# Fifteen buffers for a first pass, and expert products one quarter of a tile earlier, with three silu and two output buffers

**Profile.** The page is one execution under the profiler, slowest core; times in us unless marked ns, Lnnn a source line. Parts: engine busy times, 40 slices in busy tenths (PEclk is TensorE's granted clock), DMA queues, the critical chain, the costliest instruction groups (busy, mean ns, idle before and its releaser), DMA issues.

```text
span 1024.1 us, 17778 instructions; the slowest of 8 cores (982.3 to 1024.1 us)
## 1 busy us (share of the span) xinstructions
PE 877.2 (86%) x5871; PEld 539.4 (53%) x5871; DVE 789.7 (77%) x1090; ACT 520.5 (51%) x897; POOL 370.7 (36%) x348
## 2 busy tenths in 40 slices
PE   5955769967999989987999989787998998999984
PEld 1211334645666656655666656455655665666641
DVE  5734139166999979977999987678897997999984
ACT  0000122366666747654766665446565765676650
POOL 2324200201454444444444444343544443433321
PEclk9987889989999999989999998989999998999998
DMA  8999994854799999999999999999999999999951
GB/s 225 280 218 242 175 221 84 163 84 83 138 186 187 180 189 175 198 182 187 196 169 188 184 186 184 180 187 183 193 185 189 186 175 193 189 160 181 169 106 52
DMA packets 36602, 180.10 MB, mean 176 GB/s; under 512 B 7456, under 2 KB 7584, under 8 KB 22048
## 3 DMA queue, kind: packets, MB, share of 16 engines
q0 software_dynamic: 31184, 161.51, 85.5%
q1 hardware_dynamic: 5328, 17.46, 5.9%
HBM read 327.83 MB, written 16.78 MB: 337 GB/s over the span
## 4 chain that ended last, share of the span: by engine, by line
DMA 35%; DVE 22%; issue 19%; PE 15%; ACT 5%; POOL 2%; DVEq 1%; ACTq 0%; SPq 0%; POOLq 0%
DMA xb<-x,idx 19%; DMA ew<-ew,idx 11%; DMA xb<-x 5%; DVE work L965 5%; DVE work L1007 5%; DVE work L950 4%; ACT work L686 4%; PE E_ps L599 3%; DVE work L973 3%; PE K_ps L494 2%; PE Q_ps L494 2%; DVE retT L987 2%; PE V_ps L494 1%; PE K_ps L450 1%; PE O_ps L536 1%
## 5 line engine op out<-in xcount | busy, mean ns | idle before, releaser
L599 PE MATMUL E_ps<-ew,xnT 128*128 128x512 bf16 x1024 | 245.7, 392 | 42.2 <-DMA ew<-ew,idx 41.2
L680 ACT ACTIVATE work<-work 128x1024 f32<-128x1024 f32 x64 | 67.7, 1058 | 240.2 <-DVE work L1007 240.2
L599 PEld LDWEIGHTS E_ps<-ew,xnT 128*128 128x128 bf16 x1024 | 101.2, 100 | 161.1 <-issue 62.7
L965 DVE TENSOR_TENSOR_SCAN work<-mask,work 128x1024 f32<-128x1024 bf16 x64 | 146.8, 2293 | 4.6
L346 POOL DMA_INDIRECT ew<-ew,idx x64 | 90.1, 1408 | 142.7 <-PE E_ps L599 127.0
L360 POOL DMA_INDIRECT out<-yb,idx x64 | 74.0, 1156 | 178.3 <-DVE yb L1037 170.1
L578 PE MATMUL K_ps<-xnT,wck_sb 128*128 128x256 bf16 x1024 | 134.4, 289 | 1.3 <-ACT work L653 1.3
L536 PE MATMUL O_ps<-wo_sb,retT 128*128 128x512 bf16 x512 | 121.5, 380 | 8.6 <-DVE yb L1025 8.4
L578 PE MATMUL Q_ps<-xnT,wcq_sb 128*128 128x256 bf16 x1024 | 128.6, 281 | 0.0
L578 PE MATMUL V_ps<-xnT,wv_sb 128*128 128x256 bf16 x1024 | 123.8, 275 | 0.0
L661 ACT ACTIVATE work<-work,psc 128x256 f32<-128x256 f32 x256 | 116.2, 500 | 12.7 <-ACT work L653 1.1
(11 more groups left out here) (163 smaller groups left out, 1054.8 us busy)
## 6 DMA issues: line engine op xcount, KB each, us to landing
xb<-x SPq DMA_DIRECT2D x32, 512.0 KB, 6.6
ew<-wo POOLq DMA_DIRECT2D x6, 512.0 KB, 6.0
ew<-wkp POOLq DMA_DIRECT2D x2, 1024.0 KB, 15.5
wcq_sb<-wk POOLq DMA_DIRECT2D x4, 512.0 KB, 7.5
ew<-wqp POOLq DMA_DIRECT2D x2, 1024.0 KB
work<-wq POOLq DMA_DIRECT2D x4, 512.0 KB, 30.3
wv_sb<-wv POOLq DMA_DIRECT2D x1, 2048.0 KB, 42.7
ew<-ew,idx POOLq DMA_INDIRECT x128
```

The source lines that it names most:

```text
L599: i = t.matmul(E_ps[:, :], xnT_of(hc // 4, j, h), ew[q][:, j * 512:(j + 1) * 512], start=(q < 4 and j == 0), stop=(q >= 4 and j == NJ - 1))
L965: at_a = own.inc(v.tensor_tensor_scan(out=w1, data0=mask[:], data1=w1, initial=0.0, op0=ALU.mult, op1=ALU.add))
```

**Starting point.**

| what | before |
|---|---|
| median of 3 runs | 1023.55 us (1020.25 to 1027.04) |
| the profiled execution, its own time | 1025.99 us |
| its span in the profile, slowest core (6) | 1024.1 us |
| spans of the eight cores | 982.3 to 1024.1 us |
| mean granted clock of TensorE, core 6 | 0.940 |
| TensorE matmuls, busy | 877.2 us, 86% |
| VectorE | 789.7 us, 77% |
| ScalarE | 520.5 us, 51% |
| GpSimd | 370.7 us, 36% |
| chain that ended last | DMA 35%, VectorE 22%, issue 19%, TensorE 15% |
| DMA | 180.10 MB, mean 176 GB/s |

**Task.**

```python
xn = layernorm(x)
# attention branch
key, value, query = xn @ Wk.T + bk, xn @ Wv.T + bv, xn @ Wq.T + bq
kp = tanh(key @ Wkp.T + bkp) * phase_scale
qp = tanh(query @ Wqp.T + bqp) * phase_scale
mr = cumsum(value * cos(kp)) within chunks of 64 rows   # mi with sin
ret = (mr * cos(qp) + mi * sin(qp)) / sqrt(D)
s = xn + layernorm(ret, ln_g, ln_b) @ Wo.T + bo
# expert branch: for each chunk of 128 rows of xn
proj = chunk.mean(rows) @ hyperplanes                   # 6 values
e1 = the expert whose bits are proj > 0                 # 64 experts
e2 = e1 with the weakest bit flipped
f = 0.5 * (chunk @ W[e1] + chunk @ W[e2])
out = x + s * silu(f)
```

**Modification.** The first pass gets fifteen buffers: the seven of x and eight in the places of the weights wv and wo, which are loaded or written later. The loads of wkp and wk are issued four and two chunks later; those of wo no longer wait for the end of the sums, and two of its eight blocks move from x buffers to `xnT`. Wqp, wq and wv are loaded after the first two gathers of x, ahead of the others. The transposes of the first tile move from the first fold into the second, and VectorE sums ln_g times Wo before it normalizes the first x rows. The expert product of half chunk hc runs in step hc + 2 in place of hc + 3, with three buffers for silu (`NG`) and two for output (`NY`). The core of the diff:

```diff
 NX = 7
+NXP = 15
 NSL = 7
 LAST = NSTEP + 5
-ELAG = 3
-NG = 2
-NY = 3
+ELAG = 2
+NG = 3
+NY = 2
...
         wo_f = [ew[k][:, h * 2048:(h + 1) * 2048].bitcast(F32)
-                for k in (2, 3, 6) for h in range(2)] + [xb[k][:] for k in (5, 6)]
+                for k in (2, 3, 6) for h in range(2)] + [xnT[k][:].bitcast(F32) for k in (1, 2)]
...
+        xp = [b[:] for b in xb] + [W[nm][:, k * 2048:(k + 1) * 2048].bitcast(F32)
+                                   for nm in ("wv", "wo") for k in range(4)]
...
             for c in range(NC):
-                if c >= NX:
-                    s.wait_ge(p_emb, c - NX + 1)
-                s.dma_start(out=xb[c % NX][:],
-                            in_=x_h[c * 128:(c + 1) * 128, :]).then_inc(d_x[c % NX], 16)
+                if c >= NXP:
+                    s.wait_ge(p_emb, c - NXP + 1)
+                s.dma_start(out=xp[c % NXP],
+                            in_=x_h[c * 128:(c + 1) * 128, :]).then_inc(d_x[c % NXP], 16)
...
                 row_stats(c)
-                if 22 <= c < 24:
-                    half_of_phase("wkp", 4, c - 22)
-                if 26 <= c < 30:
-                    quarter(wk_sb, "wk", d_wk, c - 26)
-            g.wait_ge(p_emb, NC)
+                if 26 <= c < 28:
+                    half_of_phase("wkp", 4, c - 26)
+                elif c >= 28:
+                    quarter(wk_sb, "wk", d_wk, c - 28)
             for j in range(NJ):
                 g.dma_start(out=wo_f[j], in_=wo_h[j * 128:(j + 1) * 128, :]).then_inc(d_wo, 16)
-            for hh in range(2):
-                half_of_phase("wqp", 0, hh)
-            for q in range(4):
-                quarter(wq_sb, "wq", d_wq, q)
...
             g.wait_ge(v_idx, 1)
-            for p in range(5):
+            gather_x(0)
+            gather_x(1)
+            for hh in range(2):
+                half_of_phase("wqp", 0, hh)
+            for q in range(4):
+                quarter(wq_sb, "wq", d_wq, q)
+            g.dma_start(out=W["wv"][:], in_=w_h["wv"]).then_inc(d_w["wv"], 16)
+            for p in range(2, NX):
                 gather_x(p)
-            g.dma_start(out=W["wv"][:], in_=w_h["wv"]).then_inc(d_w["wv"], 16)
             g.wait_ge(p_fold, 16)
             gather_other(0)
             gather_other(1)
             g.wait_ge(v_wo, 16)
             g.wait_ge(v_accb, 1)
-            gather_x(5)
-            gather_other(2)
-            gather_hub(2)
-            gather_x(6)
             g.wait_ge(p_fold, 32)
             gather_hub(0)
             gather_hub(1)
+            gather_hub(2)
+            gather_other(2)
             gather_hub(3)
...
             def fold(w, wp, wn, landed):
...
-                    if w == 0 and m in (6, 10):
-                        transposes((m - 6) // 2)
-                        transposes((m - 6) // 2 + 1)
...
+                    if w == 1 and m in (5, 9):
+
+                        t.wait_ge(v_bcol, 1)
+                        transposes((m - 5) // 2)
+                        transposes((m - 5) // 2 + 1)
...
             bias_row_out(0)
             bias_col_out(0)
+            wo_acc(yb[:, 0:D], C_G, v_accg)
+            bias_row_out(1)
             for G in range(5):
                 xn_half(G)
-            wo_acc(yb[:, 0:D], C_G, v_accg)
-            wo_acc(gb[:], C_B, v_accb)
-            bias_row_out(1)
+            wo_acc(gb[:, 0:D], C_B, v_accb)
             wo_centred()
             bias_col_out(1)
             out_bias()
```

More of the change, by code:

```diff
@@ L155, in build_program @@
         d_wo = sem("d_wo")
-        d_x = [sem(f"d_x{k}") for k in range(NX)]
+        d_x = [sem(f"d_x{k}") for k in range(NXP)]
         d_ew = [sem(f"d_ew{k}") for k in range(NSL)]
@@ L444, in bias_cols, with row_sums, fold @@
                 i.then_inc(p_bcol, 1)
-            for c in range(NC):
+            def row_sums(c):
                 t.wait_ge(g_rstd, c + 1)
-                for half, bank in ((0, K_ps), (1, Q_ps)):
+                for half, bank in ((0, E_ps), (1, O_ps)):
                     i = t.matmul(bank[0:32, :], zst[:, c * 32:(c + 1) * 32],
-                                 xb[c % NX][:, half * 512:half * 512 + 512],
+                                 xp[c % NXP][:, half * 512:half * 512 + 512],
                                  start=(c == 0), stop=(c == NC - 1))
                 i.then_inc(p_emb, 1)
+            def fold(w, wp, wn, landed):
+                for m in range(16):
+                    q = 16 * w + m
+                    if q >= 3:
+                        t.wait_ge(a_fold, q - 2)
+                    d0, half = m // 2, m % 2
+                    if m % 4 == 0:
+                        t.wait_ge(landed[m // 4], 16)
+                    for j in range(NJ):
+                        i = t.matmul(fold_bank[q % 3][:, :],
+                                     wn[:, d0 * D + j * 128:d0 * D + (j + 1) * 128],
+                                     wp(j, half * 512, half * 512 + 512),
+                                     start=(j == 0), stop=(j == NJ - 1))
+                    i.then_inc(p_fold, 1)
+                    if w == 1 and m in (5, 9):
+                        t.wait_ge(v_bcol, 1)
+                        transposes((m - 5) // 2)
+                        transposes((m - 5) // 2 + 1)
+            for c in range(NC):
+                row_sums(c)
             t.wait_ge(v_nat, 1)
-            t.matmul(V_ps[0][0:32, 0:1], murs_n, ones_f[:, 0:1], start=True, stop=True)
+            t.matmul(V_ps[1][0:32, 384:385], murs_n, ones_f[:, 0:1], start=True, stop=True)
             t.wait_ge(d_id, 16)
@@ L504, in tensor_program @@
             bias_cols(0)
-            t.wait_ge(v_bcol, 1)
             fold(0, wkp_sb, wk_sb, d_wk)
+            t.wait_ge(d_w["wqp"], 32)
+            t.wait_ge(v_row, 2)
+            bias_rows(1, wqp_sb)
             t.wait_ge(v_accg, 1)
@@ L511, in tensor_program @@
                          start=True, stop=True).then_inc(p_cm, 1)
-            t.wait_ge(d_w["wqp"], 32)
-            bias_rows(1, wqp_sb)
             fold(1, wqp_sb, wq_sb, d_wq)
@@ L612, in evict @@
                 s.wait_ge(p_T, G + 1)
+                if G == 4:
+                    s.wait_ge(v_wo, 16)
+                    s.wait_ge(v_accb, 1)
                 if tt >= 3:
@@ L627, in scalar_program @@
                     in_=fold_bank[q % 3][:, :], func=AF.Copy).then_inc(a_fold, 1)
-                if q in (5, 9):
-                    evict((q - 5) // 2)
-                    evict((q - 5) // 2 + 1)
+                if q in (21, 25):
+                    evict((q - 21) // 2)
+                    evict((q - 21) // 2 + 1)
             for n in range(LAST):
@@ L692, in bn_halves @@
             def bn_halves(c):
-                v.wait_ge(d_x[c % NX], 16 * (c // NX + 1))
+                v.wait_ge(d_x[c % NXP], 16 * (c // NXP + 1))
                 if c >= 2:
@@ L698, in bn_halves @@
                         out=bst[:, (c % 2) * 12 + k * 6:(c % 2) * 12 + k * 6 + 6],
-                        in_=xb[c % NX][:, k * 512:k * 512 + 512]))
+                        in_=xp[c % NXP][:, k * 512:k * 512 + 512]))
                 return at
@@ L726, in gate_and_order @@
                 v.wait_ge(p_nat, 1)
-                own.inc(v.tensor_copy(out=msum, in_=V_ps[0][0:32, 0:1]))
+                own.inc(v.tensor_copy(out=msum, in_=V_ps[1][0:32, 384:385]))
                 own.inc(v.tensor_copy(out=natT, in_=V_ps[1][0:32, 0:384]))
                 own.wait()
-                for half, bank in ((0, K_ps), (1, Q_ps)):
+                for half, bank in ((0, E_ps), (1, O_ps)):
                     own.tell(v.tensor_scalar(out=emb[:, half * 512:half * 512 + 512],
```

**Effect.** Faster: a run takes 0.64% less time than it did.

The changed kernel took 1019.15 us (median of 14 runs) against 1026.68 us for the kernel before, timed beside it. The ratio is 0.9936, with a 95% interval of 0.9912 to 0.9959: faster by 0.6%, about 6.6 us, where 1003 us had been forecast.

The account below looks back on a forecast made before the run. The prediction took the order of arrivals to bound the kernel before the loop and full DMA engines in it. From 1023.5 us it took 18 (start) and 11.5 (earlier expert products), added 9 (output buffers): 1003 us, range 984 to 1024.

Parts of the forecast that it names:

- The fold of the key weights: Before the loop: its transposes wait for gathered x rows behind wo, wqp and wq; VectorE's 19.27 us stall leaves the path.
- step 0 to start 18 us earlier: Start of the loop: with the stall gone, step 0 begins about 18 us before its 194.43 us.
- The third gather of x, put behind wv: Before step 0: this gather now follows wv, so not all of the rest of the start moves up.
- Expert products one step earlier: In the loop: gather demand comes one step, 11.55 us, earlier, worth nearly its whole length as the loop waits for DMA.
- The failed step: In the loop: earlier expert products save 11.5 us, and waits for stores with two output buffers cost about 9 us.
- a price of the two output buffers: In the loop: VectorE waits for late stores, costing part of a step now and then, about 9 us in all.
- The rival that the forecast named: In the loop: store waits return every step, 0.7 us more in each of 64, about 1040 us; slower by over 1%: 0.14.

**Why the prediction was wrong.**

The main cause of the outcome: the change cut the buffers of the output from three to two, and in a loop whose DMA engines are full a store takes longer to land than two buffers allow. VectorE waited 67.0 us in all for stores, where it had waited 4.8 us. In the kernel before, two output buffers alone cost 1.1%, about 11 us. With the third buffer given back to the change, the room made by small tiles, the kernel took 0.9727 of the time before in place of 0.9936. Those two ratios are of two sessions; on the chip of the second, the two halves of the change, timed apart (its first pass and loads, 0.9787, and its three constants of the loop, 1.0101), multiply to 0.9886. So the missing buffer cost the change some 16 to 21 us, more than half of the 27 us that it gains with three.

- The fold of the key weights was said to stop for gathered rows of x that stood behind other loads, and step 0 to start 18 us earlier once that was gone. It started 22.3 us earlier (172.10 against 194.43 us), and with the start of the change alone the kernel took 993.65 us against 1015.04 us, 21 us less: the gain arrived whole. The size was near, its make-up was not, and that is partly luck. The forecast began from the 19.27 us that VectorE idled. In the trace, the indices that the fold and the gathers wait for were ready 21.3 us earlier (84.6 against 105.9 us), and TensorE, which had stood still for 9.3 us in the fold for the gathered rows, no longer did: its last product for the folds' biases began 33.6 us earlier (157.0 against 190.6 us). VectorE took a third of that back: it sums the bias and centres wo from 145.7 to 168.2 us, and TensorE waits 9.5 us for it. The third gather of x, put behind wv, was expected to hold the start, but its rows were waited for only on a transpose of TensorE.
- Expert products one step earlier were said to bring 11.55 us, a whole step, as the DMA engines limit the loop. The share of the DMA engines from 205 to 240 us did rise, from 0.47 to 0.67, and the direction was right. With three output buffers, the change with the earlier products took 0.9727 and the change without them 0.9787 of the time before: 0.6%, about 6 us, uncertain by 4.5. With two, on the kernel before, it was 1.0101 with them and 1.0111 without: nothing clear of noise. The term was about twice too large, and in a kernel with two output buffers none of it could be seen. In both kernels with three buffers the DMA engines are full from 240 to 920 us (shares of 0.99 to 1.02), and most of their steps still take 11.56 us, their own chain.
- The failed step is what the forecast made of the loop: 11.5 us for the earlier products, less a price of the two output buffers by which waits are nearly free, "While the DMA engines stay busy that costs only part of a step now and then, about 9 us". Together that is a loop 2.5 us shorter. The loop's part of the change alone made the kernel before 1.0% slower, about 10 us, and in the trace of the change the loop with its drain is 13.3 us longer. The forecast had the place right, from a gather that took 35.56 us to land right behind a store, and its 9 us are near the 11 us that the buffer costs by itself; in the change, where the buffer also takes what the earlier products would bring, it costs 16 to 21. It took the waiting for harmless as long as the DMA engines keep working. But VectorE carries the chain from step to step, and a wait in the midst of its output lengthens the step by as much: one of 3.59 us made a step of 15.09 us out of 11.56, and 67.0 us of such waits stand beside 64.6 us of lengthened steps. The transfers end about 20 us earlier than before, the execution only 9 us.
- The wait returned in 24 of the 64 steps, neither once nor in all of them, in groups of up to eleven steps in a row; why in these was not tried. The rival that the forecast named, a wait in every step with a time of 1040 us, went too far for the whole (and its 0.7 us in each of 64 steps, 45 us on top of 1003, would give 1048), but what it feared, a store kept waiting by the gathers, is what happened.

By the measured ratios, about 22 us came from the start, and the loop gave 10 to 16 of them back; what is left of the whole change, as measured, is some 7 us.

That the cause of a late store is the traffic of the gathers was shown by leaving out about half of the expert gathers: with two output buffers the stores then landed in 4.6 us at the median in place of 17.2, and the waits for them fell to 0.5 us. In the trace the stores, the expert gathers and the gathers of x all go by one queue, q0, which carries 161.51 of 180.10 MB; the loads of SyncE account for the 17.46 MB of the only other one that carries data of the kernel. With three output buffers a store lands in 24.2 us at the median and the larger expert gathers in 24.8, which fits a common queue; whether the order in it or the shared load makes the delay was not separated. The Trainium skill's page "DMA: Bandwidth & Descriptors" (section "SWDGE vs HWDGE vs iDMA") says that of the queues for descriptors generated in software "only 1 is allocated"; the trace agrees, with all three kinds on q0. The Trainium skill's page "DMA: Bandwidth & Descriptors" (section "Anatomy of one DMA — SWDGE (gpsimd) path") fits one such transfer as 2.0 us and its bytes at 436 GB/s, which for a store of 256 KB makes an estimate of 2.6 us; the quickest store here landed in 2.7 us, and the median one of the full loop, with three buffers, in 24.2 us.

**What to carry to other kernels.**

Size an output buffer by the time that its store takes to land under the load of the loop, which the trace gives, and not by that of a lone store: here 24.2 us at the median against 2.7 at the least. When memory is short, look first for a buffer whose writer is not on the chain from step to step (no run here tried one); here, waits of the engine that carries that chain were paid nearly in full even while the DMA engines were busy. And look for small tiles that are dead before a buffer is first used: here they paid for the third buffer, and with it the kernel took 987.67 us against 1015.04.

**What the runs showed of the hardware.**

In the changed kernel with three output buffers, whose DMA engines are full from 240 to 920 us, the landing of a store of 256 KB spread from 2.7 to 37.8 us in one execution. With about half of the expert gathers left out it spread from 2.8 to 8.3 us, and the eight cores, which had differed by 28.9 us in the changed kernel (986.2 to 1015.1 us), came within 3.6 us of each other (948.3 to 951.9 us). The two executions were on different occasions, and each is one. So the differences between the cores seem to come with that traffic; whether they come from which gathers are skipped on a core or from the sharing of the memory was not tried.
